# Eight-head attention re-associated, with probabilities normalised by a product with a diagonal

## What was changed

The sum of the probabilities is taken by ACT with the exponential (`accum_out`), DVE inverts it, and POOL multiplies the identity by the inverse sums. PE multiplies the probabilities by this diagonal, which transposes and normalises them. The normalised tokens are multiplied by `mo` of two heads at a time (`tokens_out`, with `mo` split in high and low parts by ACT and DVE in the expert stage) and the result is split again. The transposed probabilities weigh it (`weigh3`), and all heads add up in one bank of PSUM, which begins with the transposed tokens. The sum stands with channels on the partitions: it is copied to SBUF and transposed back for the statistics, and its copy is added to the residual at the end. The first `keep_clock` has 6 products for 8, the one of 4 behind the heads goes.

```diff
             def turn3(h):
-                pe.wait_ge(exp3_done, NCH * (h + 1))
+                pe.wait_ge(pn3_done, h + 1)
                 if h >= 2:
                     pe.wait_ge(ptlo_done, h - 1)
                 for k in range(NCH):
                     for c in range(NCH):
-                        i = pe.transpose(PS[:, PT3_BANK[h % 2], T * k + P * c:T * k + P * c + P], p3[:, h % 2, c, P * k:P * k + P], ident)
+                        i = pe.matmul(PS[:, PT3_BANK[h % 2], T * k + P * c:T * k + P * c + P], p3[:, h % 2, c, P * k:P * k + P],
+                                      diag[:, h % 2, c, :], start=True, stop=True)
...
+            def tokens_out(u):
...
+                for k in range(NCH):
...
+                    pe.matmul(outp, x_hi[:, 1, at], w_hi, start=(k == 0), stop=False)
+                    pe.matmul(outp, x_hi[:, 1, at], w_lo, start=False, stop=False)
+                    i = pe.matmul(outp, x_lo[:, 1, at], w_hi, start=False, stop=(k == NCH - 1))
+                i.then_inc(u3_ready, 1)
+
+            def weigh3(h):
+                u, s = divmod(h, 2)
+                pe.wait_ge(u3hi_done, u + 1)
                 pe.wait_ge(pthi_done, h + 1)
...
-                for n, (l, k) in enumerate(((xs_hi, 0), (xs_hi, 1), (xs_lo, 0), (xs_lo, 1))):
-                    pe.matmul(outp, l[:, k, :], pt_hi[:, h % 2, k, :], start=(n == 0), stop=False)
+                outp = PS[:, ACC_BANK, 0:T]
+                for k in range(NCH):
+                    pe.matmul(outp, u_hi[:, u % 2, k, s, :], pt_hi[:, h % 2, k, :], start=False, stop=False)
+                pe.wait_ge(u3lo_done, u + 1)
+                for k in range(NCH):
+                    pe.matmul(outp, u_lo[:, u % 2, k, s, :], pt_hi[:, h % 2, k, :], start=False, stop=False)
                 pe.wait_ge(ptlo_done, h + 1)
                 for k in range(NCH):
-                    i = pe.matmul(outp, xs_hi[:, k, :], pt_lo[:, h % 2, k, :], start=False, stop=(k == NCH - 1))
-                i.then_inc(ctx3_ready, 1)
-
-            def out3(h):
-                pe.wait_ge(ctx3_done, h + 1)
...
-                for c in range(NCH):
-                    i = pe.matmul(out3_place(h)[:, (C + 1) * c:(C + 1) * c + C + 1], ctx3[:, h % 2, P * c:P * c + P],
-                                  mo[:, h, :], start=True, stop=True)
-                i.then_inc(out3_ready, 1)
+                    i = pe.matmul(outp, u_hi[:, u % 2, k, s, :], pt_lo[:, h % 2, k, :], start=False,
+                                  stop=(h == HEADS - 1 and k == NCH - 1))
+                i.then_inc(pu3_ready, 1)
...
-            for i in range(1, HEADS + 3):
-                if i <= HEADS:
-                    turn3(i - 1)
+            for i in range(1, HEADS + 2):
                 if i + 1 < HEADS:
                     s3(i + 1)
...
+                if i < HEADS:
+                    turn3(i - 1)
+                if i % 2 == 0 and i // 2 < UNITS:
+                    tokens_out(i // 2)
+                if i >= 2:
+                    weigh3(i - 2)
+                if i == HEADS - 1:
+                    turn3(i)
                 if i == 3:
                     q3(3)
 
-
-            keep_clock(4, F1_BANK[0])
-            pe.wait_ge(out3_added, NCH * HEADS)
-            for c in range(NCH):
-                pe.matmul(PS[:, RES_BANK, P * c:P * c + P], tok[:, c, :], ident, start=(c == 0), stop=False)
+            for c in range(NCH):
+                pe.wait_ge(yt_done, c + 1)
+                pe.transpose(PS[:, YT_BANK[c], 0:P], yt[:, P * c:P * c + P], ident).then_inc(yt_ready, 1)
             keep_clock(5, F1_BANK[0])
...
+            for h in range(HEADS):
+                pool.wait_ge(rr3_done, h + 1)
+                for c in range(NCH):
+                    if h >= 2 and c == 0:
+                        pool.wait_ge(pt3_ready, h - 1)
+                    i = pool.tensor_scalar(diag[:, h % 2, c, :], ident, rr3[:, h, c:c + 1], 0.0, ALU.mult, ALU.add)
+                i.then_inc(pn3_done, 1)
...
                     act.activation(p3[:, h % 2, c, :], s3_place(h, c), ACT.Exp, scale=-1.0,
-                                   bias=mn3[:, h, c:c + 1]).then_inc(exp3_done, 1)
+                                   bias=mn3[:, h, c:c + 1], accum_out=sum3[:, h, c:c + 1]).then_inc(exp3_done, 1)
...
+            act.wait_ge(pu3_ready, HEADS)
+            for c in range(NCH):
+                act.copy(yt[:, P * c:P * c + P], PS[:, ACC_BANK, P * c:P * c + P]).then_inc(yt_done, 1)
...
+            def inverse_sums(h):
+                dve.wait_ge(exp3_done, NCH * (h + 1))
+                dve.reciprocal(rr3[:, h, :], sum3[:, h, :]).then_inc(rr3_done, 1)
```

More of the change, by code:

```diff
@@ L169, in build @@
         q_hi, q_lo = sb("q_hi", [P, 2, 2, T], F32R), sb("q_lo", [P, 2, 2, T], F32R)
-        xs_hi, xs_lo = sb("xs_hi", [P, NCH, C], F32R), sb("xs_lo", [P, NCH, C], F32R)
+        mo_hi, mo_lo = sb("mo_hi", [P, HEADS, C], F32R), sb("mo_lo", [P, HEADS, C], F32R)
+        u_hi, u_lo = sb("u_hi", [P, 2, NCH, 2, C], F32R), sb("u_lo", [P, 2, NCH, 2, C], F32R)
+        sum3 = sb("sum3", [P, HEADS, NCH])
+        diag = sb("diag", [P, 2, NCH, P])
         mn3 = sb("mn3", [P, HEADS, NCH])
@@ L173, in build @@
         pt_hi, pt_lo = sb("pt_hi", [P, 2, NCH, T], F32R), sb("pt_lo", [P, 2, NCH, T], F32R)
-        ctx3 = sb("ctx3", [P, 2, T])
         rr3 = sb("rr3", [P, HEADS, NCH])
+        yt = sb("yt", [P, T])
         xf = sb("xf", [P, NCH, C])
@@ L226, in build @@
         wf_ready, wf_done = sems("wf_ready wf_done")
[L227 to L230, removed]
+        mohi_done, molo_done, q3_ready, q3hi_done, q3lo_done, s3_ready, min3_done, exp3_done, pt3_ready = sems(
+            "mohi_done molo_done q3_ready q3hi_done q3lo_done s3_ready min3_done exp3_done pt3_ready")
+        pthi_done, ptlo_done, rr3_done, pn3_done, u3_ready, u3hi_done, u3lo_done, pu3_ready = sems(
+            "pthi_done ptlo_done rr3_done pn3_done u3_ready u3hi_done u3lo_done pu3_ready")
+        yt_done, yt_ready = sems("yt_done yt_ready")
         xsum_ready, xsum_done, res_ready, res_done, f1_ready, f1_done, f_ready, o_done, stored = sems(
@@ L250, in q3_bank @@
         def q3_bank(u):
-            return CTX3_BANK[0] if u == 1 else Q3_BANK
+            return U3_BANK[1] if u == 1 else Q3_BANK
         def q3_place(u, s):
-            return PS[:, OUT3_BANK if (u, s) == (0, 1) else q3_bank(u), T * s:T * s + T]
+            return PS[:, U3_BANK[0] if (u, s) == (0, 1) else q3_bank(u), T * s:T * s + T]
         def s3_place(h, c):
@@ L266, in u1_pairs @@
             return (0, 1) if n == 0 else (n + 1,)
-        def out3_place(h):
-            return PS[:, Q3_BANK if h >= 2 and h % 2 == 0 else OUT3_BANK, 0:NCH * (C + 1)]
         def split_count(h):
@@ L300, in build @@
         ROUTE_BANK, H_BANK, EO_BANK, WF_BANK = 7, (3, 4, 2, 1), (5, 6, 0), 4
-        S3_BANK, PT3_BANK, CTX3_BANK, Q3_BANK, OUT3_BANK = (0, 1), (2, 3), (4, 5), 6, 7
-        XSUM_BANK, F1_BANK, F_BANK, RES_BANK = (0, 7), (1, 2, 3, 4), 5, 6
+        S3_BANK, PT3_BANK, U3_BANK, Q3_BANK, ACC_BANK = (0, 1), (2, 3), (5, 4), 6, 7
+        YT_BANK, XSUM_BANK, F1_BANK, F_BANK, RES_BANK = (0, 3), (6, 5), (1, 2, 3, 4), 0, ACC_BANK
         @block.sync
@@ L375, in _ @@
                 pool.tensor_tensor(w1_lo[:, e, :], w1[:, e, :], w1_hi[:, e, :].bitcast(F32), ALU.subtract).then_inc(w1_split, 1)
[L376 to L380, removed]
             pool.wait_ge(loaded["wf2"], 16)
@@ L732, in turn3 @@
                     for c in range(NCH):
-                        i = pe.transpose(PS[:, PT3_BANK[h % 2], T * k + P * c:T * k + P * c + P], p3[:, h % 2, c, P * k:P * k + P], ident)
+                        i = pe.matmul(PS[:, PT3_BANK[h % 2], T * k + P * c:T * k + P * c + P], p3[:, h % 2, c, P * k:P * k + P],
+                                      diag[:, h % 2, c, :], start=True, stop=True)
                 i.then_inc(pt3_ready, 1)
-            def context3(h):
-                pe.wait_ge(pthi_done, h + 1)
[L738 to L742, removed]
-                for n, (l, k) in enumerate(((xs_hi, 0), (xs_hi, 1), (xs_lo, 0), (xs_lo, 1))):
-                    pe.matmul(outp, l[:, k, :], pt_hi[:, h % 2, k, :], start=(n == 0), stop=False)
+            def tokens_out(u):
+                pe.wait_ge(mohi_done, u + 1)
+                pe.wait_ge(molo_done, u + 1)
+                if u == 0:
+                    pe.wait_ge(q3lo_done, 2)
+                elif u == 1:
+                    pe.wait_ge(q3lo_done, 3)
+                else:
+                    pe.wait_ge(u3lo_done, u - 1)
+                for k in range(NCH):
+                    outp = PS[:, U3_BANK[u % 2], T * k:T * k + T]
+                    at = slice(P * k, P * k + P)
+                    w_hi = mo_hi[:, 2 * u:2 * u + 2, :].rearrange("p h c -> p (h c)")
+                    w_lo = mo_lo[:, 2 * u:2 * u + 2, :].rearrange("p h c -> p (h c)")
+                    pe.matmul(outp, x_hi[:, 1, at], w_hi, start=(k == 0), stop=False)
```

(100 more changed lines are left out.)

## What the kernel has to compute

```python
    def _L3_attn_ref(x, Wq, bq, Wk, bk, Wv, bv, Wo, bo):
        b, s, d = x.shape
        h = NUM_HEADS     # 8
        hd = d            # 128
        q = (x @ Wq.T + bq).reshape(b, s, h, hd)
        k = (x @ Wk.T + bk).reshape(b, s, h, hd)
        v = (x @ Wv.T + bv).reshape(b, s, h, hd)
        scores = jnp.einsum('bqhd,bkhd->bhqk', q, k) / jnp.sqrt(jnp.float32(hd))
        attn = jax.nn.softmax(scores, axis=-1)
        ctx = jnp.einsum('bhqk,bkhd->bqhd', attn, v).reshape(b, s, h * hd)
        return ctx @ Wo.T + bo
    ...
    t = t + _L3_attn_ref(_ln_t(t), ...)
    t = t + _L3_ffn_ref(_ln_t(t), ...)
    x = _from_tokens(t, x)
```

## The kernel as it stood

| | before |
|---|---|
| time, median of 3 runs | 93.05 us (93.02 to 93.21) |
| profiled execution, its time | 93.27 us |
| its span in the profile | 91.3 us |
| PE busy | 84.7 us (93%) |
| DVE busy | 59.2 us (65%) |
| ACT busy | 47.1 us (52%) |
| POOL busy | 24.0 us (26%) |
| PE share of the chain that ended last | 77% |

### Profiler output for the unedited kernel

One profiled execution on the slowest core, in us unless ns is written; L12 is line 12 of the kernel. 1 busy time (PEld: TensorE's weight loads), 2 busy tenths in 40 slices (PEclk: granted clock), 3 DMA queues, 4 the chain that ended last, 5 costly groups with the idle time before them and its releaser, 6 DMA issues.

```text
span 91.3 us, 1894 instructions; the slowest of 8 cores (90.6 to 91.3 us)
## 1 busy us (share of the span) xinstructions
PE 84.7 (93%) x675; PEld 75.2 (82%) x675; DVE 59.2 (65%) x205; ACT 47.1 (52%) x113; POOL 24.0 (26%) x48
## 2 busy tenths in 40 slices
PE   5998986999998999999999999999999999999980
PEld 5896683888765987789999989889999998999870
DVE  4446351699647559694863546938698888689820
ACT  4130345347652438144964667436897767841650
POOL 6060089999993048000000000080000000000000
PEclk9999999999999999999999999999999999999999
DMA  2999999997000000000000000000000000000001
GB/s 31 226 219 255 296 288 324 334 338 259 20 0 0 0 11 4 0 0 0 0 7 0 0 0 0 0 0 7 0 0 0 0 4 0 7 0 0 0 0 57
DMA packets 2058, 6.14 MB, mean 67 GB/s; under 512 B 241, under 2 KB 1026, under 8 KB 1794
## 3 DMA queue, kind: packets, MB, share of 16 engines
q1 hardware_dynamic: 2048, 6.03, 22.5%
q10 hardware_dynamic: 2, 0.00, 0.0%
HBM read 5.90 MB, written 0.13 MB: 66 GB/s over the span
## 4 chain that ended last, share of the span: by engine, by line
PE 77%; DVE 9%; ACT 5%; DMA 4%; issue 3%; DVEq 0%; ACTq 0%
PE PS L660 8%; PE PS L391 5%; PE PS L744 4%; PE PS L733 4%; PE PS L756 4%; DMA in_a<-dram_a 4%; PE PS L443 3%; PE PS L479 3%; PE PS L492 3%; PE PS L457 2%; PE PS L644 2%; PE PS L747 2%; PE PS L645 2%; PE PS L649 2%; PE PS L719 2%
## 5 line engine op out<-in xcount | busy, mean ns | idle before, releaser
L391 PE MATMUL PS<-zeros 128*128 128x128 f32 x100 | 15.8, 305 | 1.1 <-POOL zeros L333 1.1
L391 PEld LDWEIGHTS PS<-zeros 128*128 128x128 f32 x100 | 14.4, 218 | 2.2 <-POOL zeros L333 1.1
L660 PE MATMUL PS<-w,hT 128*128 128x128 f32 x64 | 8.4, 278 | 0.0
L1218 DVE SCALAR_TENSOR_TENSOR tok<-PS,comb,tok 128x128 f32<-128x128 f32 x16 | 4.9, 347 | 5.3 <-PE PS L660 5.3
L660 PEld LDWEIGHTS PS<-w,hT 128*128 128x128 f32 x64 | 7.7, 192 | 0.5 <-issue 0.5
L923 ACT ACTIVATE hT<-PS,in_b 128x256 f32<-128x256 f32 x16 | 6.6, 470 | 3.0 <-PE PS L660 3.0
L949 ACT ACTIVATE p<-PS,mn 128x256 f32<-128x256 f32 x16 | 6.7, 475 | 1.1 <-DVE mn L1239 0.5
L374 POOL TENSOR_TENSOR w_hi<-w,zeros 128x256 fp32r<-128x256 f32 x8 | 5.9, 743 | 4.8 <-DVE xs L1127 4.8
L378 POOL TENSOR_TENSOR xs_hi<-xs,zeros 128x256 fp32r<-128x256 f32 x1 | 0.7, 730 | 23.4 <-DVE xs L1127 23.4
L355 POOL TENSOR_TENSOR wfold<-wraw 128x1143 f32<-128x1143 f32 x3 | 6.3, 2087 | 0.0
L375 POOL TENSOR_TENSOR w_lo<-w,w_hi 128x256 fp32r<-128x256 f32 x8 | 5.9, 739 | 0.6
(11 more groups left out here) (245 smaller groups left out, 208.7 us busy)
## 6 DMA issues: line engine op xcount, KB each, us to landing
w<-dram_w SPq DMA_DIRECT2D x2, 1024.0 KB, 14.4
wraw<-dram_wv SPq DMA_DIRECT2D x1, 576.0 KB, 6.6
woT<-dram_wo SPq DMA_DIRECT2D x1, 576.0 KB, 9.0
wraw<-dram_wq SPq DMA_DIRECT2D x1, 576.0 KB, 9.8
wraw<-dram_wk SPq DMA_DIRECT2D x1, 576.0 KB, 11.1
wf1raw<-dram_wf SPq DMA_DIRECT2D x1, 256.0 KB, 15.4
wf<-dram_wf SPq DMA_DIRECT2D x1, 256.0 KB, 15.5
in_b<-dram_b SPq DMA_DIRECT2D x1, 251.5 KB, 3.8
```

The source lines that it names most:

```text
L391: pe.matmul(PS[:, bank, 0:P], zeros[:, 0:P], zeros[:, 0:P], start=True, stop=True)
L660: i = pe.matmul(PS[:, bank, at:at + C], hT[:, e % 2, hc, P * c:P * c + P], w2[:, e, hc, :], start=(hc == 0), stop=(hc == HC - 1))
```

## A guess before measuring

The matmul engine (PE) was taken to bound the eight-head attention. Turning +3.5, folded output +2.8, output product -3.0 make +3.3; with 1.2 saved behind, 93.05 + 3.3 - 1.2 = 95.15, rounded to 95.1 us, range 94.2 to 96.2.

## Timing with the edit

Run time went up by 3.7%.

| | before | after |
|---|---|---|
| time, median (runs side by side) | 93.13 us (93.02 to 93.28, 4 runs) | 96.60 us (96.36 to 96.83, 4 runs) |
| profiled execution, its time | 93.27 us | 96.52 us |
| its span | 91.3 us | 94.7 us |
| PE busy | 84.7 us | 86.8 us |

The ratio is 1.0372, with a 95% interval of 1.0347 to 1.0396: the change makes the kernel slower by 3.7%, or 3.5 us.

The account below looks back on a forecast made before the run.

Parts of the forecast that it names:

- re-association, with the shorter way to the statistics: Eight heads and their end: tokens times folded output adds 2.8 us, dropped output products return 3.0 us, the ending 1.2 us.
- product in place of transposition: Turning the probabilities on PE: an fp32 product takes two passes, a transposition one; 0.44 us more per head, 3.5 us in all.
- waiting for the diagonal: PE ahead of the transposing products: new waits come to no more than the short wait the first transposition loses; 0 net.
- sum: Forecast total for the stretch from folded queries to statistics: +2.1 us, from 3.3 us later weighing and 1.2 us saved behind it.
- the chain to the diagonal: Exponential, inverse sum, diagonal, transposition in each head: longer than before, but with about a head's period of room.
- the last weighing: End of the eight heads on PE: 3.5 + 2.8 - 3.0 = 3.3 us later than the last context ended before.
- PE bounds the heads: Eight-head attention, 60.31 to 81.43 us: the chain of waits runs through PE without a pause, so each added product costs fully.
- tokens times folded output: New PE work in the heads: six products of 256 columns per pair of heads, 0.70 us; four pairs 2.8 us.
- the way from the last weighing to the statistics: Behind the heads: two half copies, two transpositions and the statistics take 1.45 us in place of 2.65 us, 1.2 us less.
- the splitting of the folded weights: Expert stage: making the high and low parts of the folded weights goes into idle time, with no time added.

## Looking back

### Why the prediction was wrong

The direction was right, the size was not: 95.1 us was forecast, with 94.2 to 96.2, and 96.6 us were measured. 2.05 us more were forecast and 3.5 us came.

The main cause of the slowdown is the product that took the transposition's place. An fp32 product with a diagonal costs PE twice what a transposition of the same block costs, 0.89 us per head against 0.44 us, and PE had no room. With this product alone put into the kernel before, the stretch from the first product of the folded queries to the last mean and variance took 27.07 us against 23.74 us, and the kernel 97.2 us against 93.15 us. With the change complete but for transpositions in its place (a kernel that leaves the normalisation out), the kernel took 92.97 us, no slower than before. The Trainium skill, "Perfetto Trace Analysis", section Transposes, says to use transpose for a transposition, as opposed to a standard matmul; by that rule, the trace agrees, 0.44 us against 0.89 us. The Trainium skill, "FP8 and Floating Point Precision", section TensorE Precision Notes, gives true FP32 four passes through the array; by the profile, an fp32 product of 128 columns takes 0.22 us (0.89 / 4) and an fp32r product of 256 columns 0.118 us, a factor of 3.8 per column. That is near the four in time, though the profile lists each such product as two records.

In this stretch the runs give the following account, against before (23.74 us). The kernel of the first row leaves the normalisation out, and so does that of the second; each row is the difference to the row above it, so that the second also holds what the sums and their reads cost outside the wait.

| | forecast | measured | from |
|---|---|---|---|
| re-association, with the shorter way to the statistics | -1.4 | -1.2 | 22.57 us with the re-association alone |
| product in place of transposition | +3.5 | +3.7 | 26.3 us with the product, its diagonal off the path |
| waiting for the diagonal | 0, made up for by a wait that goes | +0.5 | 26.8 us with the change complete |
| sum | +2.1 | +3.1 | |

Point by point:

- That the chain to the diagonal, exponential, inverse sum, diagonal, transposition, has about a head's period of room, and that new waits come to no more than the short wait that the first transposition loses: this step failed. That short wait was 0.2 us (0.66 us in place of 0.44 us); the new waits are 0.5 us for the diagonal and 0.44 us at the last weighing. The room is there for the first seven heads, where PE waits for no diagonal at all. For the last head, the order on PE leaves one weighing, 0.71 us, between the product of the head before and its own, not a whole head. Its exponentials stand on ACT behind two roundings of 0.60 us, their sums are read out (2 x 0.2 us), then DVE inverts and GpSimd takes 0.72 us for two diagonals. PE's weight loads stood idle for 0.5 us. With the diagonal off the path, the stretch was 0.5 us shorter; with the sums not read, 0.2 to 0.3 us. The chain cost more in a kernel with less work on PE: between the two kernels with transpositions, with and without it, the stretch differs by 1.1 us (23.65 and 22.57 us).
- That the re-association gives back 1.4 us: 0.2 us too much, by the same misjudged waits. Before, the output products of earlier heads stood between the last contexts and covered their waits for the roundings. Now nothing does, and the last weighing takes 1.15 us in place of 0.71 us.
- So the last weighing ends 4.3 us later in the stretch (25.4 us after its start, where the last context ended after 21.1 us), not 3.3 us.
- That PE bounds the heads, and that each added product is paid in full: right for the changed kernel up to its last head, where PE waits. With the product alone in the kernel before, 3.3 us of the 3.6 us showed, since it also swallowed a wait of 0.26 us. The product's term was 0.2 us too small in the changed kernel; less than 0.1 us of that is the price of a head, 0.89 us and not 0.88 us, and where the rest arises is not settled.
- That tokens times folded output takes 0.70 us per pair of heads: right, 0.71 us.
- That the way from the last weighing to the statistics takes 1.45 us: right. It is 1.44 us (85.82 to 87.26 us).
- That the splitting of the folded weights goes into idle time of the expert stage: right. A core with the full clock took 17.7 us there, before 17.8 us.
- What the sum had no term for: the other 0.4 us of the time. With the stretch's 3.1 us alone the time would have been about 96.2 us, at the upper edge of the range; it takes this part too to leave it. The stretch is 3.1 us longer on every core, the time 3.5 us. In the profiled execution two cores were granted 0.94 and 0.89 of the clock in two windows of 5 us in the expert stage, ahead of all that is slower, and lost 0.6 us against a core at full clock. Of the four runs, the fastest, 96.36 us, had every core at 0.998 or more; in the three others, 96.52 to 96.83 us, the lowest core had 0.989 to 0.992. In the two kernels whose cores kept the full clock, or nearly (with the diagonal off the path, and without the read of the sums), the time rose by 2.6 and 2.8 us, by as much as the stretch did. They run the same instructions in the expert stage, so those instructions alone don't bring the lower clock on; what does is not known. The kernel with the product alone also shows slower single cores, up to 95.7 us at a granted clock of 0.999, so the clock is not all of it; this stays open.

### What to carry to other kernels

Where PE is the bound, count records, not calls: a transposition by identity is one record of 128 fp32 columns, and the same block issued as an fp32 product, with the identity or with a diagonal, is two. The re-association on its own, with no normalisation, shortened the stretch by 1.2 us, and the scaling, with its product and its wait, lengthened it by 4.3 us. Whether a scaling folded into the transposition is cheap where PE has room was not tested.

A chain over four engines may have room in the middle of a pipeline and none at its end. Follow the last iteration by itself, with the work that stands ahead of it in each engine's queue, and ask what used to fill the gaps there.

### What the runs showed of the hardware

- An exponential that also sums its row brings an instruction of its own, ACTIVATION_READ_ACCUMULATOR: 209 ns each, 3.3 us of ACT in all, for one value per row.
- GpSimd takes 0.37 us to scale a 128 x 128 fp32 block by a column, and 0.63 us for 128 x 512 by a constant, in the kernel before: four times the columns for 1.7 times the time.
- Per column, an fp32 transposition (0.11 us for 128 columns) costs 1.9 times what an fp32r product costs (0.118 us for 256), and an fp32 product 3.8 times.
- The granted clock of one pair of cores fell to 0.81 of full speed from 54 to 57 us (0.94 and 0.89 are the means of the two windows of 5 us around it), with PE busy throughout, both ahead of the drop and during it; the other six cores, two of the same die among them, ran the same instructions at 1.00.
